# New orders on all engines between the convolution and the scatters of a convolution, attention and mixture-of-experts kernel

### What does this kernel compute?

```python
x = _L0_conv_ref(x, ...)             # 1x1, deformable 3x3, 1x1, group norms, relu(out + x)
t = _to_tokens(x)                    # (4, 256, 256)
t = t + attn(_ln_t(t))               # softmax(Q K^T / sqrt(256)) V Wo + bo
xf = _ln_t(t).reshape(1024, 256)     # (t - mean) / sqrt(var + 1e-5)
logits = xf @ gate_w + expert_bias
probs = softmax(logits)
rw, sel = top_k(probs, 2)
rw = rw / (rw.sum(-1, keepdims=True) + 1e-08)
for e in range(8):                   # combine[n, e] = rw where e was selected
    hidden = silu(xf @ w_gate[e]) * (xf @ w_value[e])
    acc = acc + combine[:, e, None] * (hidden @ w_out[e])
return _from_tokens(t + acc, x)
```

### What does the change do?

Logits are computed from the rows before normalisation: the transposes take `t_tok`, the gate matrix has its column means taken off (`gate_c`), and the logits are multiplied by 1/std when the bias is added. GpSimd scatters group 0 between its powers for batches 2 and 3, and a scatter waits for the normalised rows. Four low halves instead of eight are made before the first tile, three of them after GpSimd has issued its last scatter (`scat_issued`); ScalarE makes twelve high halves ahead instead of eight. TensorE's filler matmuls are put in three places. The orders of calls of attention change on TensorE, ScalarE, VectorE and GpSimd.

```diff
-        HALVES_AHEAD = 8
-        def halves_of(s):
-            return (HALVES_AHEAD + s,) if s < NE - 2 else (2 * NE - 2, 2 * NE - 1) if s == NE - 2 else ()
+        LOW_AHEAD, HIGH_AHEAD = 4, 12
+        LOW_OF = ((4,), (5, 6), (7, 8), (9,), (10, 11), (12, 13), (14, 15))
+        HIGH_OF = ((), (), (), (12,), (13,), (14,), (15,))
...
# GpSimd
                 pool.wait_ge(S["slot_set"], group_of(i // TB) + 1)
+                pool.wait_ge(S["xn2"], i + 1)
...
-            for b in range(B):
-                inv_std("ln2", Q_LN2 + b * TB, TB, b + 1)
-            for i in range(TT):
+            inv_std("ln2", Q_LN2, TB, 1)
+            inv_std("ln2", Q_LN2 + TB, TB, 2)
+            scatter(0)
+            inv_std("ln2", Q_LN2 + 2 * TB, TB, 3)
+            scatter(1)
+            scatter(2)
+            scatter(3)
+            inv_std("ln2", Q_LN2 + 3 * TB, TB, 4)
+            for i in range(4, TT):
                 scatter(i)
+            pool.sem_inc(S["scat_issued"], 1)
...
# TensorE
-                pe.wait_ge(S[f"xn{stage}"], TB * (b + 1))
+                pe.wait_ge(S["xn1" if stage == 1 else "t2_set"], TB * (b + 1))
...
+                        rows_of = xrow if stage == 1 else t_tok
...
-                        last = pe.matmul(..., xnT[:, k, n * P:(n + 1) * P], gate_sb[:, k, :],
+                        last = pe.matmul(..., tT[:, k, n * P:(n + 1) * P], gate_c[:, k, :],
...
             scores(2)
-            context(1)
-            project_values(3)
-            weights_transposed(2)
-            project(3)
-            context(2)
-            channel_major(0, 2)
-            scores(3)
             channel_major(1, 2)
             logits(0)
             logits(1)
+            project(3)
+            weights_transposed(2)
+            project_values(3)
+            ranks(0)
+            context(2)
+            scores(3)
+            channel_major(2, 2)
+            logits(2)
             weights_transposed(3)
             context(3)
-            ranks(0)
-            channel_major(2, 2)
-            logits(2)
+            ranks(1)
             channel_major(3, 2)
-            ranks(1)
             logits(3)
             ranks(2)
...
             pe.wait_ge(S["pad_row_set"], 1)
-            keep_clock(24, 7)
+            keep_clock(12, 7)
+            pe.wait_ge(S["scat_issued"], 1)
+            keep_clock(3, 7)
+            pe.wait_ge(S["scat_done"], 16 * TT * TOPK)
+            keep_clock(3, 7)
...
# ScalarE, before tile 0
+            for n in range(4, HIGH_AHEAD):
+                up_high(n)
             rows_in(0, 0)
...
# VectorE
+                dve.scalar_tensor_tensor(gate_c, pb[4][:, at:at + NE]..., -1.0 / C, gate_sb[:], ALU.mult, ALU.add)
...
-                dve.tensor_tensor(lg[:, cols], pb[ROUTER_BANKS[g]][:, 0:n * NE]..., const_row(R_EB, NE, [P, n, NE]), ALU.add)
+                dve.wait_ge(S["ln2_rs"], GROUPS[g][-1] + 1)
+                for k, i in enumerate(tiles):
+                    q = Q_LN2 + i
+                    ins = dve.scalar_tensor_tensor(lg[:, i, :], pb[ROUTER_BANKS[g]][:, k * NE:(k + 1) * NE], rstd[:, q:q + 1],
+                                                   rows_sb[:, R_EB:R_EB + NE], ALU.mult, ALU.add)
...
-            up_low(0)
-            up_low(1)
...
             shift(1, 2)
+            router_top(0)
+            router_picked(0)
             queries_low(3)
+            router_weights(0)
+            slots(0)
             residual(2)
             ln_variance(2, 2)
+            values(3)
             row_max(3)
+            router_top(1)
             shift(2, 2)
-            router_top(0)
-            router_picked(0)
-            router_weights(0)
+            router_picked(1)
+            router_weights(1)
             residual(3)
             ln_variance(3, 2)
-            slots(0)
+            slots(1)
             shift(3, 2)
-            router_top(1)
-            router_picked(1)
-            router_weights(1)
-            slots(1)
-            up_low(2)
             router_top(2)
...
-            for n in range(3, HALVES_AHEAD):
-                up_low(n)
...
+            dve.wait_ge(S["scat_issued"], 1)
+            for n in range(1, LOW_AHEAD):
+                up_low(n)
             rows_in(0, 0)
```

More of the change, by code:

```diff
@@ L219, in conv_attn_moe_kernel @@
         late.at = NEARLY * FT * C
-        xnT = late.part(CT, T)
+        tT = late.part(CT, T)
         early.at = 0
@@ L225, in conv_attn_moe_kernel @@
         r_sc = early.part(TT)
+        gate_c = early.part(CT, NE)
         max_sc = early.part(TT)
@@ L277, in conv_attn_moe_kernel @@
         t2_set ln2_var ln2_rs ln2_ab xn2 xt2 xt2_ev lg_mm lg_set lg_sub lg_exp picked_set rank_mm pos_set row_set slot_set cnt_mm table pad_row_set pads_set
-        t2_st pad_st scat_done gx0 gx1 gx2 gx3 xg_mm xg_hi xg_lo up_hi up_lo g_mm u_mm silu h_set ht_mm ht_hi ht_lo wo_hi wo_lo yo_mm yo_ev ids_turn ids_set add_turn added
+        t2_st pad_st scat_issued scat_done gx0 gx1 gx2 gx3 xg_mm xg_hi xg_lo up_hi up_lo g_mm u_mm silu h_set ht_mm ht_hi ht_lo wo_hi wo_lo yo_mm yo_ev ids_turn ids_set add_turn added
         dve_chain zeros_set pool_z woff_z""".split()
@@ L469, in _ @@
             inv_std("ln1", Q_LN1, TB, 1)
+            inv_std("ln1", Q_LN1 + TB, TB, 2)
             inv_std("gn3", Q_GN3 + 4, 4, 2)
-            inv_std("ln1", Q_LN1 + TB, TB, 2)
             inv_std("ln1", Q_LN1 + 2 * TB, TB, 3)
             inv_std("ln1", Q_LN1 + 3 * TB, TB, 4)
-            for b in range(B):
-                inv_std("ln2", Q_LN2 + b * TB, TB, b + 1)
-            for i in range(TT):
+            inv_std("ln2", Q_LN2, TB, 1)
[7 more added lines that the diff above has]
+            for i in range(4, TT):
                 scatter(i)
+            pool.sem_inc(S["scat_issued"], 1)
             def add(j, slot_):
@@ L712, in channel_major @@
                     for i in range(TB):
-                        last = pe.transpose(pb[1][:, m * HW + i * P:m * HW + (i + 1) * P], xrow[:, TB * b + i, m * P:(m + 1) * P], ident)
+                        rows_of = xrow if stage == 1 else t_tok
+                        last = pe.transpose(pb[1][:, m * HW + i * P:m * HW + (i + 1) * P],
+                                            rows_of[:, TB * b + i, m * P:(m + 1) * P], ident)
                 last.then_inc(S[f"xt{stage}"], 1)
@@ L755, in fold_biases @@
                     one(C + CT + m, C + CT + m + 1, lambda k: wq_sb[:, k, m * P:(m + 1) * P], lambda k: vec_sb[:, V_BK + k:V_BK + k + 1])
+                pe.wait_ge(S["ld_router"], 16)
+                one(C + 2 * CT + 1, C + 2 * CT + 1 + NE, lambda k: ones, lambda k: gate_sb[:, k, :])
                 one(C + 2 * CT, C + 2 * CT + 1, lambda k: vec_sb[:, V_BQ + k:V_BQ + k + 1].broadcast_to([P, P]),
@@ L824, in logits @@
                 if g == 0:
-                    pe.wait_ge(S["ld_router"], 16)
+                    pe.wait_ge(S["fold_set"], 1)
                     pe.wait_ge(S["t_cp"], B)
@@ L832, in logits @@
                     for k in range(CT):
-                        last = pe.matmul(pb[ROUTER_BANKS[g]][:, col:col + NE], xnT[:, k, n * P:(n + 1) * P], gate_sb[:, k, :],
+                        last = pe.matmul(pb[ROUTER_BANKS[g]][:, col:col + NE], tT[:, k, n * P:(n + 1) * P], gate_c[:, k, :],
                                          start=(k == 0), stop=(k == CT - 1))
@@ L846, in _ @@
             fold_queries_keys(0)
+            fold_queries_keys(1)
             gn2_average(1)
[L848 to L851, removed]
             fold_biases()
@@ L854, in _ @@
             tokens(1)
+            conv3(1)
+            fold_values_output(0)
+            fold_values_output(1)
             gn3_average(1)
@@ L857, in _ @@
             project(0)
+            project_values(0)
             channel_major(1, 1)
-            project_values(0)
             scores(0)
@@ L862, in _ @@
             project(1)
+            tokens(3)
+            weights_transposed(0)
             project_values(1)
-            weights_transposed(0)
-            tokens(3)
+            context(0)
             channel_major(2, 1)
@@ L868, in _ @@
             project(2)
-            context(0)
             channel_major(3, 1)
@@ L872, in _ @@
             weights_transposed(1)
+            channel_major(0, 2)
+            context(1)
             scores(2)
-            context(1)
-            project_values(3)
-            weights_transposed(2)
-            project(3)
-            context(2)
-            channel_major(0, 2)
-            scores(3)
             channel_major(1, 2)
@@ L1111, in channel_major @@
                     return
-                act.activation(xnT[:, :, b * HW:(b + 1) * HW], pb[1][:].rearrange("p (m q) -> p m q", m=CT), ACT.Copy).then_inc(S["xt2_ev"], 1)
+                act.activation(tT[:, :, b * HW:(b + 1) * HW], pb[1][:].rearrange("p (m q) -> p m q", m=CT), ACT.Copy).then_inc(S["xt2_ev"], 1)
             def queries(b):
@@ L1160, in _ @@
             folded_high(wqk_r[:, 0], 2, "qk_mm", "qk_hi")
```

(96 more changed lines are left out.)

### What did one profiled run look like?

One profiled execution on the slowest core, in us unless ns is written; L12 is line 12 of the kernel. 1 busy time (PEld: TensorE's weight loads), 2 busy tenths in 40 slices (PEclk: granted clock), 3 DMA queues, 4 the chain that ended last, 5 costly groups with the idle time before them and its releaser, 6 DMA issues. The chain is left out here.

```text
span 292.4 us, 4947 instructions
## 1 busy us (share of the span) xinstructions
PE 247.0 (84%) x1442; PEld 200.9 (69%) x1443; DVE 201.2 (69%) x494; ACT 142.3 (49%) x252; POOL 97.8 (33%) x100
## 2 busy tenths in 40 slices
PE   6777699999993989976494499999999999999950
PEld 5556366655672989975483278887888888888840
DVE  0587957896787778788980258999675757666650
ACT  0276567762166767663200156666454545453620
POOL 3302533340103011004787003525354433444342
PEclk9997689999996699999589599999999999999996
DMA  6699960000290001112253662333333234333221
GB/s 216 162 364 384 387 226 3 0 0 0 86 340 8 2 0 38 36 37 93 97 183 111 167 214 40 56 53 59 52 57 56 55 45 68 54 55 48 43 31 23
DMA packets 24084, 28.89 MB, mean 99 GB/s; under 512 B 4096, under 2 KB 18944, under 8 KB 23936
## 3 DMA queue, kind: packets, MB, share of 16 engines
q1 hardware_dynamic: 16880, 20.25, 21.4%
q0 software_dynamic: 4368, 6.96, 13.0%
q10 hardware_dynamic: 2816, 1.43, 1.9%
HBM read 21.05 MB, written 7.59 MB: 98 GB/s over the span
## 5 line engine op out<-in xcount | busy, mean ns | idle before, releaser
L486 POOL DMA_INDIRECT out<-tiles,ids x23 | 42.6, 1854 | 76.2 <-DMA out<-tiles,ids 60.5
L1227 ACT ACTIVATE parts<-wo_all 128x1024 fp32r (+1 forms) x23 | 24.4, 1060 | 41.8 <-PE bank L955 41.8
L1698 DVE TENSOR_TENSOR parts<-wo_all,parts 128x1024 fp32r<-128x1024 f32 x23 | 28.2, 1226 | 12.7 <-ACT parts L1227 12.7
L922 PE MATMUL bank<-high,parts 128*128 (+1 forms) x92 | 31.6, 425 | 1.2 <-ACT parts L1233 0.9
L442 POOL TENSOR_TENSOR rstd<-var_e,neg_half 128x2 f32<-128x2 f32 (+2 forms) x13 | 9.8, 759 | 64.0 <-DVE var_e L1458 45.6
L926 PE MATMUL bank<-high,parts 128*128 (+1 forms) x92 | 29.4, 401 | 0.0
L1358 DVE TENSOR_TENSOR wo_all<-bank,wo_all 128x512 f32<-128x512 f32 x36 | 23.1, 684 | 6.5 <-PE bank L606 6.5
L449 POOL TENSOR_TENSOR parts<-wv_all,parts 64x512 fp32r<-64x512 f32 x12 | 16.1, 1346 | 32.4 <-DVE parts L1339 22.0
L458 POOL DMA_INDIRECT routed<-xrow,slot x16 | 20.8, 1299 | 5.5 <-issue 4.6
L722 PE MATMUL bank<-parts 128*128 128x256 f32 (+1 forms) x144 | 21.6, 308 | 0.7 <-ACT parts L1110 0.7
L1727 DVE TENSOR_SCALAR tiles<-bank,tiles 128x256 f32<-128x256 f32 x23 | 11.1, 483 | 14.6 <-PE bank L955 14.6
(11 more groups left out here) (190 smaller groups left out, 565.9 us busy)
## 6 DMA issues: line engine op xcount, KB each, us to landing
wg_all<-in_w_gate SPq DMA_DIRECT2D x8, 512.0 KB, 10.0
wv_all<-in_w_value SPq DMA_DIRECT2D x8, 512.0 KB, 11.6
wo_all<-in_w_out SPq DMA_DIRECT2D x8, 512.0 KB, 7.0
tiles<-routed SPq DMA_DIRECT2D x24, 132.5 KB, 2.1
sel_om_sb<-in_sel POOLq DMA_DIRECT2D x1, 1152.0 KB, 6.7
x_sb<-in_x SPq DMA_DIRECT2D x4, 256.0 KB, 4.7
out<-t_tok SPq DMA_DIRECT2D x4, 256.0 KB, 2.2
routed<-pad_rows SPq DMA_DIRECT2D x5, 132.5 KB, 3.0
```

Of the source, the lines that this page charges most:

```text
L486: pool.indirect_dma_start(out, bass.IndirectOffsetOnAxis(ap=ids[:, slot_:slot_ + 1], axis=0), y_moe[:, slot_, :], None, compute_op=ALU.add ...
L922: pe.matmul(o, xgT[:, slot_, 0, k * P:(k + 1) * P], w_high(k), start=(k == 0), stop=False)
L1227: act.activation(wo_r[:, 0, :], wo_all[:, bass.ds(e * (FT * C), FT * C)], ACT.Copy).then_inc(S["wo_hi"], 1)
L1698: dve.tensor_tensor(wo_r[:, 1, :], wo_all[:, bass.ds(e * (FT * C), FT * C)], wo_r[:, 0, :].bitcast(F32), ALU.subtract).then_inc(S["wo_lo"], 1)
```

### How fast was the old version?

| what | value |
|---|---|
| time, median of 3 | 296.78 us |
| profiled execution, its own time | 294.26 us |
| its span | 292.4 us |
| TensorE / VectorE / ScalarE / GpSimd busy | 84% / 69% / 49% / 33% |
| VectorE busy, 180 to 190 us | 9.11 of 10 us |
| TensorE's granted clock 150 to 160, 160 to 170, 170 to 180 us | 1.00, 0.66, 1.00 |
| TensorE busy, 160 to 170 us | 4.87 of 10 us |

### What was expected?

The prediction took the sixteen GpSimd scatters, then the expert tiles waiting for the last one, to set the time where the change acts; -12 - 1 + 3.5 = -9.5 us gave 287.3 us, range 282.5 to 292.5 us.

### Faster or slower?

Faster: a run takes 3.8% less time than it did.

The changed kernel took 287.9 us (median of 4 executions, 284.15 to 291.28) beside 296.71 us for the kernel before: 0.9619 of its time, 95% interval 0.9528 to 0.971. In a second set it took 285.32 us (4 executions, 283.36 to 287.99), ratio 0.9649, interval 0.9593 to 0.9706.

A forecast was written before the change was run, and what follows sets the result against it.

The forecast's parts named there:

- -12 us to tile 0: From the scatters to the first expert tile: the transfer to that tile comes about 12 us sooner.
- The first scatters start 7 us sooner: Scatters on GpSimd: the first starts near 128.5 us instead of 135.6 us, 7 us earlier.
- The last scatter would end near 149 us: End of GpSimd's sixteen scatters, at 0.96 plus 0.30 us each: near 149 us instead of 160.9 us.
- The last slots, forecast to stay near 144 us: Routing ahead of the last scatters: last slots must be ready by about 144 us, as they already are.
- The stuck scatter goes away, 4.9 us: Scatters beside VectorE's low halves: the one scatter taking 5.85 us instead of 0.96 us disappears, 4.9 us.
- nothing new behind the last scatter: From last scatter to tile 0: the landing, the tile load of 2.12 us and first transposes stay as before.
- About 1 us for the clock: TensorE ahead of the first tile: fillers lying closer to it spare some slow clock, 1 us less.
- +3.5 us for low halves among the tiles: VectorE during tiles 0 to 7: twelve low halves instead of eight fall there, costing 3.5 us.
- The rest keeps its pace: The remaining expert tiles, held by TensorE and the serial adds: no change in pace.
- The other side: Attention and first eight tiles: last slots 6 us later, tiles 7 us dearer, giving 298 us; chance of slower 0.05.

### Why was the prediction right in its sum, and where its steps missed?

The forecast was 287.3 us, from -12 us to tile 0, -1 us for the clock and +3.5 us for low halves among the first tiles; measured were 287.9 and 285.3 us (medians of two sets of four executions), where the kernel before took 296.7 us. Two executions of the changed kernel were traced, the first of 289.1 us, the second of 283.4 us. The terms for the clock and the first tiles held. The -12 us came out in the second trace only, and by luck in part: what its steps missed on either side nearly cancelled.

**Main cause.** The scatters of group 0 are issued while batches 2 and 3 are still in attention and routing. Twelve of sixteen scatters are then out when the last slots are known, where seven were, and tile 0 follows the last slots after 13.61 us (first trace) and 12.81 us (second) instead of 20.92 us: in the second 8.1 of the 10.9 us between the spans. The last scatter ends 9.2 us sooner after the last slots; five scatters more out, at 1.26 us each, are 6.3 us of it, and 2.7 us is the held scatter, which took 3.17 us instead of 5.85 us. With GpSimd's order alone put back, the stretch is 21.11 us again and the kernel takes 0.990 (0.982 to 0.998) of the time of the one before instead of 0.962 to 0.965. The sooner slots of group 0 are the other half of it. They are known 20.1 us ahead of the last slots in the second trace, 9.3 us in the kernel before. There the slots were ready at 134.66 us and GpSimd's last power ended at 134.62 us, so the new order of GpSimd alone could not have sent a scatter sooner.

**What the unscaled rows are for.** With the new orders but logits from normalised rows the kernel took 304.5 us. It still had twelve scatters out at the last slots and reached tile 0 12.62 us after them, but the last slots came 83.14 us after the start of the reordered part instead of 65.18 and 63.63 us. So in these orders the unscaled rows keep the stretch ahead of the last slots short; with normalised rows in an order made for them nothing was measured.

**"The first scatters start 7 us sooner": right in kind, too small.** They start 8.4 us sooner in the first trace and 15.0 us in the second. Of the difference between the two, 3.4 us arose before the reordered part began and most of the rest with a granted clock of 0.50 to 0.64 between 84 and 94 us, where the second trace has 1.00.

**"The last scatter would end near 149 us": near in the second trace, 4.5 us too soon for the first.** It ended at 153.54 and 147.46 us, and tile 0 came at 158.09 and 152.33 us, 6.6 and 12.3 us sooner than 164.66 us, where 12 us were forecast. The sixteen don't run in one row, as the forecast had them (sixteen times 0.96 and 0.30 us, which is 20.2 us and not 20.3 us): between the eighth and the ninth GpSimd waits for batch 3's variance and computes its power (137.87 to 139.89 us in the first trace), and group 1's slots are ready only at 139.83 us. The last slots, forecast to stay near 144 us, came at 144.5 us in the first trace and at 139.5 us in the second; 4.2 us of that trace's 12.3 us are these, a term that the forecast put at nothing (1.3 us of them arose ahead of the reordered part and can't be put down to the change).

**"The stuck scatter goes away, 4.9 us": wrong.** One scatter still took 4.00 us, in the second trace 3.17 us, because the semaphore count that should hold VectorE back, placed behind the scatters, came while some of them were still to run. And the step was wrong on the path as well, where the forecast had nothing new behind the last scatter. With a small memset on GpSimd's engine in place of that bare count, no scatter took over 1.09 us, yet tile 0 came 12.89 us after the last slots against 12.81 us, and the kernel took 286.8 us. Two things were as long. ScalarE now makes eight high halves just there, where it was idle before (busy 0.00 of 10 us from 150 to 160 us); with the memset they ran from 147.00 to 154.68 us and ended just as tile 0 arrived, in the second trace of the changed kernel from 145.13 to 152.81 us. And the last scatter, though it left GpSimd sooner, took 4.8 us instead of 2.7 us to land, so the tile loads were let go no sooner. What slowed the landing is open. The earlier start of the scatters and the earlier last slots gave more than forecast and made up for all this. The chip shows the size of the whole low-half plan by itself: put alone into the kernel before it gave 0.65% (294.8 us), 3.9 us less from the last slots to tile 0 and 3.1 us more from there to the seventh add.

**"About 1 us for the clock": right.** From tile 0 to the first add it took 11.54 and 11.52 us instead of 12.91 us. The fillers lie closer to tile 0, and between 150 and 160 us the clock was 0.99 in the first trace and 1.00 in the second. Before, it was 0.66 in the window that tile 0 fell into, behind 8.00 us in which TensorE had stood idle (0.61 us after the change):

```profile
164.66 0.69 PE L900 MATMUL bank<-mats_sb,tiles 128*128 128x128 f32 x2 [8.00 <-DMA tiles<-routed]
```

The Trainium skill, "TensorE: Matmul & The Clock Gate", Part 1, has the clock fall when TensorE goes idle; the windows agree. So does the kernel with eight low halves ahead again, where TensorE idled for 4.19 us ahead of its last fillers: the clock was 0.66 between 150 and 160 us, and tile 0 to the first add took 12.43 us.

**"+3.5 us for low halves among the tiles": right in size.** First to seventh add took 33.85 and 32.73 us instead of 29.77 us: +4.1 and +3.0 us. With eight low halves ahead instead of four it was 30.65 us, so they account for 2.1 of the 3.0 us in the changed kernel; what the rest is stays open. The low-half plan alone, in the kernel before, added 2.95 us (32.72 us). With eight ahead the last scatter was held for 7.71 us, and the time stayed at 286.3 us.

**"The rest keeps its pace": right.** Seventh to last add: 78.03 and 79.16 us, before 79.42 us.

**The other side** (the last slots 6 us later, the first tiles 7 us dearer) did not come about: in the second trace the last slots were sooner by 2.9 us after the start of the reordered part, and the stretch from tile 0 to the seventh add was dearer by 1.6 us.

### What carries over to other kernels?

When a serial queue of transfers stands between two stages, count how many of them are out at the moment the last input is known, since only those left over lie on the path; here a GpSimd that idles behind one late variance (9.81 us in the changed kernel with GpSimd's old order) cost 7.5 to 8.3 us on the way to tile 0, while moving the low halves away from the 5.85 us scatter that caught the eye gave 3.9 us there. Removing a visible hold is worth only the distance to the next path, so look first at what else must be finished when it ends. An order of calls and the data that it needs go together: moved early, a call that still waits holds everything behind it in its engine's queue.

### What did the runs show of the hardware?

A scatter that starts while low halves run back to back on VectorE (two inputs from SBUF, one output) is held until the last of them ends: 5.85 us with a row of five, 4.00 us from inside the first of three, 3.17 us from inside the second of three, 7.71 us from inside the second of seven, each time ending 0.83 to 0.85 us after the last low half. A scatter that had begun before the row is not held: with 0.12 us of head start, in the second trace of the changed kernel (143.03 us, the row from 143.15 us), it took 0.96 us. The Trainium skill, "SBUF — State Buffer", section "SBUF: two separate sides", says of the port pair that VectorE and GpSimd share that it is an exclusive lock, held for a whole instruction, and that VectorE instructions with two SBUF inputs are among those that take it, against a GpSimd instruction that reads SBUF. The runs agree that the scatter, which takes its slot numbers from SBUF, is blocked; they add that GpSimd did not get in between one low half and the next, over up to six of them.

A bare semaphore count on GpSimd behind its scatters does not mean that they are done: in the first trace of the changed kernel VectorE passed it with two scatters still to start (147.96 us, the last one at 152.58 us), and with GpSimd's old order with eight (148.70 us, the last one at 160.92 us). Counted up by a small memset of the engine, the go-ahead came behind the last scatter: memset at 147.10 us, first low half at 147.26 us, last scatter from 146.15 us for 0.96 us.
